# Second group's statistics moved behind the first scores, and dummy products redistributed, in a fused attention and expert kernel

## The edit

The statistics and high and low parts of the second group (`stat1`, 1) go from the end of slot 0 to slot 2, and the stacks of the second to fourth head each one slot earlier. WARM falls from 31 to 22, and FILLS has other slots: 0, 1, 2, 4, 7, 13, 16, 20 and so on where there were 0, 3, 6, 14, 14, 16, 17 and so on. The rows of the fourth group are loaded ahead of head 4's restack and not head 8's, the shared up weights ahead of head 7's and not head 4's. The other tables have new slots.

```diff
-TAILS = ((2, 0, 2, 0, 8, 10, 3, 6, 12, 13, 17, 18, 20, 22),
-         (1, 1, 2, 2, 7, 7, 7, 8, 10, 12, 15, 19, 26, 32),
-         (1, 1, 3, 5, 13, 15, 3, 9, 11, 18, 18, 30, 35, 35),
-         (0, 0, 0, 0, 0, 16, 3, 8, 15, 18, 18, 20, 21, 22))
-VALS_AT = (0, 27, 54, 62)
-STAT_AT = (12, 28)
-PREP_AT = (3, 23, 34)
-STACKS = (20, 2, 4, 7)
-SMALL = 29
+TAILS = ((0, 2, 1, 3, 8, 10, 5, 8, 12, 14, 16, 17, 20, 21),
+         (2, 0, 2, 0, 6, 7, 4, 9, 10, 12, 16, 19, 29, 32),
+         (1, 3, 2, 5, 13, 15, 5, 6, 11, 17, 19, 26, 33, 35),
+         (0, 0, 0, 2, 9, 12, 0, 5, 9, 16, 17, 21, 22, 22))
+VALS_AT = (3, 22, 51, 64)
+STAT_AT = (2, 10, 30)
+PREP_AT = (3, 25, 32)
+STACKS = (53, 1, 2, 6)
+SMALL = 31
 BIAS = 35
-ZERO = 89
-DERIVE = 91
-SPLITS = (54, 55, 56, 59, 76, 91)
-UP_FILL = (90, 93, 88, 90)
-WARM = 31
-FILLS = (30, 16, 6, 14, 68, 65, 39, 14, 86, 32, 0, 3, 30, 17, 140, 134, 233, 215, 247, 187, 161, 250)
-ROWS_AT = (4, 8)
+ZERO = 88
+DERIVE = 90
+SPLITS = (56, 56, 57, 58, 79, 82)
+UP_FILL = (91, 93, 84, 88)
+WARM = 22
+FILLS = (20, 38, 0, 30, 7, 13, 1, 53, 16, 4, 57, 2, 121, 66, 104, 175, 135, 218, 203, 241, 179, 276)
+ROWS_AT = (4, 4)
 SMALL_LD = 8
-SUP_LD = 4
+SUP_LD = 7
...
-        if g > 1:
-            slots[STAT_AT[g - 2]].insert(0, ("stat1", g))
+        if g > 0:
+            slots[STAT_AT[g - 1]].insert(0, ("stat1", g))
...
-    slots[0][:0] = [("stat1", 0), ("prep", 0), ("stack", 0), ("init",), ("stat1", 1)]
+    slots[0][:0] = [("stat1", 0), ("prep", 0), ("stack", 0), ("init",)]
```

## The program it belongs to

```python
qh = layernorm(x).reshape(b * 8, 32, 512); kh = vh = ctx.reshape(b * 8, 32, 512)
sm = softmax(einsum('bdm,bdn->bmn', qh, kh) / sqrt(32), axis=-1)
x  = x + tanh(g_xattn) * einsum('bmn,bcn->bcm', sm, vh).reshape(b, 256, 512)
xf = layernorm(x)
w  = softmax(mask_top6(xf @ Wg + bg))
routed = sum_n w[:, n] * ((silu(xf @ Wgate[n] + bgate[n]) * (xf @ Wup[n] + bup[n])) @ Wdown[n] + bdown[n])
shared = silu(xf @ Ws_up + bs_up) @ Ws_down + bs_down
x = x + tanh(g_ffn) * (routed + shared)
```

## The kernel as it stood

| what | value |
| --- | --- |
| time, median of 3 runs | 230.9 us (230.88 to 232.03) |
| the profiled execution | 231.67 us; span of the slowest core 229.8 us (cores 227.3 to 229.8) |
| mean granted TensorE clock of the cores | 0.977 to 0.985 |
| busy: TensorE | 218.5 us (95%) |
| busy: VectorE, ScalarE, GpSimd | 110.6, 115.1, 141.3 us |
| chain that ended last | TensorE 43%, VectorE 1% of the span |

### Profiler output for the unedited kernel

The page is one execution under the profiler, slowest core; times in us unless marked ns, Lnnn a source line. Parts: engine busy times, 40 slices in busy tenths (PEclk is TensorE's granted clock), DMA queues, the critical chain, the costliest instruction groups (busy, mean ns, idle before and its releaser), DMA issues. The chain is left out here.

```text
span 229.8 us, 3461 instructions; the slowest of 8 cores (227.3 to 229.8 us)
## 1 busy us (share of the span) xinstructions
PE 218.5 (95%) x1212; PEld 150.6 (66%) x1212; DVE 110.6 (48%) x205; ACT 115.1 (50%) x200; POOL 141.3 (61%) x134
## 2 busy tenths in 40 slices
PE   7979999988999999999998999999999999999994
PEld 2436445352554462596976888888888888888882
DVE  3677856583659541382594294044134134224404
ACT  4797887791879994644461352243243333333100
POOL 4376985874668999333549478664665765765120
PEclk9985999997999999999999999999999999999999
DMA  7369644433433700899993000000000000000004
GB/s 132 103 149 223 157 119 80 105 82 94 103 93 81 250 3 3 260 282 299 287 316 110 1 3 0 0 0 3 0 0 0 0 3 0 0 0 1 3 0 183
DMA packets 15577, 20.28 MB, mean 88 GB/s; under 512 B 2684, under 2 KB 8856, under 8 KB 15560
## 3 DMA queue, kind: packets, MB, share of 16 engines
q1 hardware_dynamic: 15560, 20.06, 31.7%
HBM read 13.68 MB, written 1.05 MB: 64 GB/s over the span
## 5 line engine op out<-in xcount | busy, mean ns | idle before, releaser
L710 DVE TENSOR_REDUCE negmax<-ps_s 128x1 fp32r<-128x512 f32 x64 | 42.2, 687 | 23.4 <-PE ps_s L881 23.0
L514 POOL TENSOR_TENSOR arena<-probs,arena 128x512 fp32r<-128x512 f32 x30 | 39.2, 1312 | 15.2 <-ACT arena L638 15.2
L638 ACT ACTIVATE arena<-probs 128x512 fp32r<-128x512 f32 x30 | 18.9, 632 | 54.4 <-PE ps_t L823 19.8
L600 ACT ACTIVATE probs<-ps_t 128x512 f32<-128x512 f32 x64 | 36.4, 596 | 14.0 <-PE ps_t L902 13.4
L519 POOL TENSOR_TENSOR arena<-hv,arena 128x512 fp32r<-128x512 f32 x16 | 21.0, 1311 | 25.6 <-DVE arena L808 25.6
L881 PE MATMUL ps_s<-arena 96*128 96x512 f32 x64 | 30.9, 485 | 3.3 <-DVE negmax L710 1.4
L902 PE MATMUL ps_t<-arena 97*128 97x512 f32 x64 | 28.0, 442 | 1.5 <-ACT arena L592 1.1
L492 POOL TENSOR_TENSOR sdn_raw<-probs 128x512 f32<-128x512 f32 x16 | 20.5, 1278 | 9.6 <-PE ps_d L927 5.5
L881 PEld LDWEIGHTS ps_s<-arena 96*128 96x128 f32 x64 | 12.7, 200 | 19.0 <-DVE negmax L710 8.5
L821 PE MATMUL ps_t<-xt,arena 128*128 128x512 f32 (+1 forms) x64 | 23.5, 367 | 0.5 <-ACT hv L657 0.5
L821 PE MATMUL ps_s<-xt,arena 128*128 128x512 f32 (+1 forms) x64 | 23.4, 366 | 0.1
(11 more groups left out here) (165 smaller groups left out, 409.3 us busy)
## 6 DMA issues: line engine op xcount, KB each, us to landing
arena<-arena SPq DMA_DIRECT2D x81, 64.0 KB, 2.0
probs<-in_L_ffn_Wgate SPq DMA_DIRECT2D x5, 512.0 KB, 10.3
probs<-in_L_ffn_Wup SPq DMA_DIRECT2D x5, 512.0 KB, 10.5
probs<-in_L_ffn_Wdown SPq DMA_DIRECT2D x5, 512.0 KB, 11.3
xa<-in_x SPq DMA_DIRECT2D x4, 256.0 KB, 3.5
ct<-in_ctx SPq DMA_DIRECT2D x4, 256.0 KB, 4.3
sup_raw<-in_L_ffn_Ws_up SPq DMA_DIRECT2D x1, 1024.0 KB, 9.3
sdn_raw<-in_L_ffn_Ws_down SPq DMA_DIRECT2D x1, 1024.0 KB, 10.7
```

The costliest lines, as they stand in the source:

```text
L514: gp.tensor_tensor(shaped(w_slot(u)[:, 1, :], src), src, shaped(w_slot(u)[:, 0, :], src).bitcast(F32), ALU.subtract).then_inc(wlo_rdy, 1)
L600: nc.scalar.activation(probs[:, g % 2, h % HG, c, :], ps_t[c % 2][:], ACT.Exp).then_inc(t_free, 1)
L638: nc.scalar.activation(shaped(w_slot(u)[:, 0, :], src), src, ACT.Copy).then_inc(whi_rdy, 1)
L710: v.tensor_reduce(negmax[:, h % 2, c:c + 1], ps_s[c % 2][:], axis=AX.X, op=ALU.max, negate=True)\
```

## A guess before measuring

TensorE never idles from 126 us on, so only bringing it sooner through the first 95 us counts. Front 1.2, queue 0.7 and clock 0.8 sum to 2.7 us: 230.9 to 228.2 us, range 225.7 to 231.2 us.

## On the chip

The edit saved 1.2% of the run time.

The changed kernel takes 228.56 us (median of 4 runs, 227.77 to 229.21) against 231.31 us for the kernel before, timed beside it (4 runs): a ratio of 0.9884, with a 95% interval of 0.985 to 0.9918. That is 2.75 us, or 1.2%, faster. The profiled execution took 227.77 us; the spans of its cores are 223.9 to 225.9 us. Four executions, of the kernel before and of two kernels tried later, were in a slower state, at 254 to 256 us with the cores of one die at a lower clock, and are left out of all medians, ratios and spans.

What follows compares the result with a forecast made beforehand.

Steps and rivals of the forecast that it cites:

- Front: Kernel start to the first transposed product at 16.08 us: fewer dummies let operands set the start, 1.2 us off.
- Queue: SyncE's queue, eleventh head's wait at 52 us: fourth group's rows issued earlier, operands perhaps 2 us sooner, 0.7 us off.
- Clock: TensorE's half-clock stretch at 54 us, after the eleventh head's wait: 0.8 us counted of the two microseconds it cost.
- the first fall: TensorE's half clock near 20 us: stays, since gaps between the first scores remain; nothing gained.
- Later tables: New places of pieces from slot 8 on: no term in the forecast sum, nothing counted.
- The feared way: First scores: clock falls some 4 us earlier, recovers no sooner, 52 us wait stays; about 232.4 us; slower given 0.18.

## Review

### Why the total was right though steps of it were not

**The outcome.** The forecast was 228.2 us, 2.7 us faster; measured were 228.56 us and 2.75 us (the kernel before, timed again beside it, took 231.31 us and not 230.9 us). The direction, the size and the range held. Of the steps that led to it, three did not hold as they were put, and their errors cancelled by luck.

**The main cause.** The kernel is faster because two parts of the change work as a pair: the front (22 dummy products in place of 31, the second group's statistics and the stacks at other early slots) and the order of SyncE's queue (the rows of the fourth group loaded earlier, the 1 MB of shared up weights later). Together, with all later tables as before, they take 0.9925 (0.9899 to 0.9950) of the time before, 1.7 us less. The front alone takes 1.0025 (1.0000 to 1.0051), so it gains nothing, and the queue alone 0.9953 (0.9934 to 0.9972). What joins them is the fifth head, the first whose stacked operands all come by DMA (the restack): the last of them landed at 25.6 us in the mean of the cores, both before and with the front alone, and at 21.9 us with the queue alone and 21.7 us with both. The later tables, which place the pieces from slot 8 on, take 0.9965 (0.9942 to 0.9989) alone, 0.8 us less. 0.9925 times 0.9965 is 0.9890, and the whole change has 0.9884, so the parts make up the whole within the intervals.

**Front, 1.2 us: right as a step, wrong as a term of its own.** The forecast said that fewer dummies let operands set the start, that the moved statistics take back a part, and that the first transposed product, which waits for ScalarE, comes 1.2 us sooner. It came 1.06 us sooner in the mean of the cores (16.36 to 15.30 us). Neither the dummies nor the statistics give that alone: with 31 dummies put back into the changed kernel it came at 16.69 us, with the statistics put back at 15.95 us. But the prediction counted this as a term that owes nothing to the queue. With the front alone, TensorE came a microsecond sooner to the first score of the fifth head, whose restacked operands were not there, and waited 1.81 us in the mean where it had waited 0.78 us in all before. The first shared-up product, at the end of the attention, then came at 95.32 us against 95.24 us. That was the first step that failed: front and queue were added up as if each were worth its price alone. The front's term came through in the whole change because that reorders the queue too.

**Queue, 0.7 us: right in the mechanism, wrong in the place.** The prediction looked at one core, where the eleventh head waits 1.04 us at 52 us, and took a late issue for the reason. The issue of that head's operands did come sooner, by 1.4 us in the mean of the cores (its last issue ends at 47.7 us and not 49.1 us), and no core waits there now; two cores wait 0.6 and 1.0 us for earlier heads. On the core that was looked at, one issue of that head took 1.9 us and not 0.6 us, so the wait of 1.04 us was in part such a stall. The costlier place is the fifth head at 25 to 27 us, for which two other cores of the kernel before waited 1.3 and 2.5 us. There the restack was issued behind the 1 MB load of the shared up weights, and with that load moved behind three heads' restacks the wait is gone. With the queue's order alone changed, the waits fell from 0.78 to 0.15 us in the mean and the time by 1.1 us. The Trainium skill, "DMA: Bandwidth & Descriptors", section "Queues, rings and completion order", says that each DMA engine takes the descriptors of one ring in order. The traces agree with that: with the front alone, the restack behind the large load landed on the slowest core seven microseconds after its last issue, where the median of such a DMA is 2.0 us.

**Clock, 0.8 us: the second step that failed.** The forecast counted 0.8 us for a second half-clock stretch near 54 us. It was there on one core of eight, and it went. But in the mean of the cores 4.05 us were lost at half clock (half of the time at a granted clock of 0.50) before and 3.84 us after, 0.2 us less. The pair of front and queue alone did bring 1.3 us (2.77 us lost); with the later tables it is lost again (these alone: 5.12 us lost). Why that is so was not isolated. The prediction's own expectation, that the first fall stays, held for the change as a whole.

**Later tables, counted as nothing: the third step that failed.** The trace before showed 2.2 us of small waits in the mean of the cores after 26 us, 0.2 to 0.5 us each, on ScalarE's shift copies, VectorE's maxima and reciprocals. The prediction passed over them. The new places take out nearly all (0.21 us are left). Alone they gave 0.8 us, as 1.1 us more were lost at half clock. This gain, which the forecast had not counted, stood in for the missing clock term: that 2.7 agrees with 2.75 is luck.

**The feared way.** The forecast feared that fewer dummies make the clock fall some 4 us earlier and recover no sooner. In the changed kernel the fall began before 14 us on three cores; it ended sooner there, too, by 20.2 us, and these cores lost 3.4 us as most others did. With 31 dummies put back into the changed kernel, five cores lost nothing to the clock, and the kernel was still slower, 230.0 us: the first score came 1.6 us later, and three cores fell to half clock anyway, the slowest of them for 10 us. That the moved statistics gain anything at the end is not shown: with them back in slot 0 the mean span of the cores was 225.72 us against 225.74 us, and the median 229.15 us against 228.56 us, with overlapping intervals.

### What to carry to other kernels

Before a gain at the front is added to the end, go to the next point that is fed from outside the engine, here the first restacked operands, and ask on every core what would arrive there sooner and whether its data would. Read the waits of all cores and not of the slowest alone, since a wait that one core shows at 52 us may sit at 26 us on another. Many waits of 0.2 to 0.5 us on a bound engine are a term of the sum, but count the clock against them.

### What was not expected of the hardware

The granted clock of the same program differs from core to core and from run to run: with 31 dummies in the changed kernel five cores kept 0.998 to 1.000 and three had 0.978 to 0.985, and core 0 of the changed kernel had 0.985, 0.975, 1.000 and 0.977 in four executions. A transposed product of one shape takes 0.63 us in the half-clock stretch and 0.40 us outside it. In the kernel before the clock of core 6 fell at 15.3 us though no listed idle ahead of it, back to the dummies, was longer than 0.79 us.

SyncE's queue, which issues small DMAs of 64 KB at 0.6 us each, stalls now and then: on each core of the kernel before, two to five single restack issues took 1.1 to 2.1 us. One of them, near 16 us, was behind the large load on all eight cores and is gone in the changed kernel; others, between 45 and 50 us, are on most cores of both kernels. Three issues take some 1.8 us; here, in the kernel before (core 6, the eleventh head's operands) and in the changed one (core 1, the twelfth's), they take more:

```profile
45.71 3.20 SPq L376 DMA_DIRECT2D arena<-arena  x3
```

```profile
46.75 3.44 SPq L376 DMA_DIRECT2D arena<-arena  x3
```

The first ended in the wait of 1.04 us at 52 us, the second in none.
